# Attention over a causal mask: chunks of 64 keys in two rounds instead of tiles of 128 keys in four

## What was changed

The causal part is cut into eight chunks of 64 tokens. Now the keys are doubled and half zeroed (on GpSimd) instead of the queries: one product per chunk and pair puts the 64 keys of the even head on partitions 0 to 63 and those of the odd head on 64 to 127, for 64 queries. v must then stand in the same two halves; four DMAs per sequence move it from `vs` to `v2`, whose other parts were zeroed once. The state has seven steps instead of three, and its products with k contract over 64 rows. Scores, mask, heads and `attnT` go in two rounds of four chunks, not four of one tile, so the order of work on TensorE, VectorE and ScalarE differs too. The loop is gone: all steps are straight code.

```diff
-VZ = 48
+CH = P // 2
+CHUNKS = L // CH
+ROUNDS = T // 2
...
-    for s in range(-2, 2):
-        step(0, s)
-
-    with engine.Fori(0, (SEQS - 4) // 2) as j:
-        step(j, 2, True)
-        step(j, 3, True)
-    for s in range(SEQS - 2, SEQS + 1):
+    for s in range(-2, SEQS + 1):
...
+        vs = [sb(f"vs{i}", [P, T, 2, DH, PAIRS]) for i in range(2)]
+        v2 = [sb(f"v2_{i}", [P, CHUNKS, 2, DH, PAIRS]) for i in range(2)]
+
+        probs = [sb(f"probs{i}", [P, GROUPS, 4, KH, CH]) for i in range(2)]
+        state = sb("state", [P, CHUNKS, KH, HALF])
+        attnT = [sb(f"attnT{i}", [P, KH, 2 * P]) for i in range(2)]
...
+                def move_v(a):
+
+                    sp.wait_ge(vz_ready, a.at(T, T))
+                    for half in range(2):
+                        for slot in range(2):
+                            sp.dma_start(v2[a.parity][CH * slot:CH * slot + CH, half:CHUNKS:2, slot],
+                                         vs[a.parity][CH * half:CH * half + CH, :, slot]).then_inc(v_moved, 16)
...
-                        nc.gpsimd.tensor_tensor(v_heads(vz[a.parity], t, 0, PAIRS), v3, s3, ALU.mult) \
+                        nc.gpsimd.tensor_tensor(vs[a.parity][:, t].rearrange("p two d g -> p g two d"), v3, s3,
+                                                ALU.mult) \
...
@@ -592,7 +602,7 @@
                     if a:
                         for t in range(T):
                             take_k(a, t)
-                    if n and not b:
+                    if n:
                         rstd_1(n)
                         norm_1(n)
                     if c:
@@ -601,14 +611,8 @@
                         norm_q(a, 0)
                         norm_q(a, 1)
                     if a:
-                        take_v(a, 0)
-                        take_v(a, 1)
-                        take_v(a, 2)
-                    if n and b:
-                        rstd_1(n)
-                        norm_1(n)
-                    if a:
-                        take_v(a, 3)
+                        for t in range(T):
+                            take_v(a, t)
                     if n:
...
-                def mask(b, t):
+                def mask(b, rnd):
 
                     for g in range(GROUPS):
-                        dve.wait_ge(scored, b.at(T * GROUPS, GROUPS * t + g + 1))
+                        dve.wait_ge(scored, b.at(ROUNDS * GROUPS, rnd * GROUPS + g + 1))
                         nc.vector.tensor_tensor(
-                            probs[t % 2][:, g].rearrange("p m e l -> p (m e) l"),
...
+                            probs[rnd][:, g].rearrange("p c m l -> p (c m) l"),
+                            score[:, g].rearrange("p c m l -> p (c m) l"),
+                            causal[:].unsqueeze(1).broadcast_to([P, 4 * KH, CH]), ALU.mult).then_inc(masked, 1)
...
+                    for half, count in ((0, 4), (1, 3)):
+                        nc.vector.tensor_tensor(
+                            state[:, half:half + 2 * count:2], kv[half],
+                            quadmask[:].unsqueeze(1).unsqueeze(1).broadcast_to([P, count, KH, HALF]),
+                            ALU.mult).then_inc(kv_out, 1)
+
+                def state_sum(b, first, last):
+
+                    for i in range(first, last):
+                        if i == 1:
+                            dve.wait_ge(kv_out, b.at(2, 2))
+                        else:
+                            dve.wait_ge(state_steps, b.at(CHUNKS - 2, i - 1))
+                        nc.vector.tensor_tensor(state[:, i], state[:, i], state[:, i - 1], ALU.add) \
                             .then_inc(state_steps, 1)
-                        if t < T - 2:
...
+
+                def residual1(b, rnd):
+
+                    dve.wait_ge(wo_ready, b.at(T, 2 * rnd + 2))
+                    if rnd == 0:
                         wait_for(dve, stored, b.at(16, -16))
                         dve.wait_ge(h_ready, b.at(T, T))
-                    nc.vector.tensor_tensor(h2[b.parity][:, t, :], tok, h[b.parity][:, t, :],
+                    pair = slice(2 * rnd, 2 * rnd + 2)
+                    nc.vector.tensor_tensor(h2[b.parity][:, pair, :], tok, h[b.parity][:, pair, :],
                                             ALU.add).then_inc(h2_ready, 1)
-                    dve.wait_ge(h2_ready, b.at(T, t + 1))
-                    nc.vector.bn_stats(st2[:, t, :], h2[b.parity][:, t, :]).then_inc(stats2, 1)
+                    dve.wait_ge(h2_ready, b.at(ROUNDS, rnd + 1))
+                    for t in range(2 * rnd, 2 * rnd + 2):
+                        nc.vector.bn_stats(st2[:, t, :], h2[b.parity][:, t, :]).then_inc(stats2, 1)
...
@@ -857,52 +869,47 @@
                         nc.vector.tensor_tensor(wvb[1][:], wvb_raw, wvb[0][:], ALU.subtract).then_inc(wvb_split, 1)
                         stats_1(n)
                     if b:
+                        state_out(b)
+                        state_sum(b, 1, 3)
                         mask(b, 0)
-                        state_out(b)
+                        state_sum(b, 3, CHUNKS - 1)
                     if c:
                         y_low(c, 0)
                     if b:
                         attn_out(b, 0)
-                        mask(b, 1)
-                        residual1(b, 0)
+                    if n and not (a and is_first(a)):
+                        stats_1(n)
                     if a:
                         clamp_q(a, 0)
                         clamp_q(a, 1)
-                    if b:
-                        attn_out(b, 1)
+                    if n:
+                        shift(n, mv1, rstd1, rstd1_ready, nmr1, nmr1_ready)
+                    if b:
+                        mask(b, 1)
                     if c:
                         y_low(c, 1)
                     if b:
-                        mask(b, 2)
-                        residual1(b, 1)
-                    if n and not (a and is_first(a)):
-                        stats_1(n)
-                    if b:
-                        attn_out(b, 2)
-                    if n:
-                        shift(n, mv1, rstd1, rstd1_ready, nmr1, nmr1_ready)
-                    if b:
-                        mask(b, 3)
-                        residual1(b, 2)
+                        residual1(b, 0)
                     if a:
                         knorm_v(a)
                         beta_logits(a)
                     if n:
                         x_low(n, 0)
-                        x_low(n, 1)
                     if a:
                         beta_of(a)
                         v_factor(a)
+                    if n:
+                        x_low(n, 1)
                     if c:
                         gate_a(c)
                     if b:
-                        attn_out(b, 3)
+                        attn_out(b, 1)
...
-                def b_scores(b, t):
...
+                def b_scores(b, rnd):
+
+                    if rnd == 0:
+                        pe.wait_ge(k_halved, b.at(KH, KH))
                         wait_for(pe, out_ready, b.at(T, -T))
-                    wait_for(pe, masked, b.at(T * GROUPS, GROUPS * t))
...
+                    wait_for(pe, masked, b.at(T * 2, 4 * rnd))
+                    for c4 in range(4):
+                        ch = 4 * rnd + c4
+                        for m in range(KH):
+                            for g in range(GROUPS):
+                                rows_ = slice(GP * g, GP * g + GP)
+                                mm = nc.tensor.matmul(score[:, g, c4, m],
+                                                      keo[b.parity][rows_, m, ch].rearrange("p e l -> p (e l)"),
+                                                      qT[b.parity][rows_, m, ch * CH:ch * CH + CH],
+                                                      start=True, stop=True)
+                                if c4 == 3 and m == KH - 1:
+                                    mm.then_inc(scored, 1)
 
                 def b_kv(b):
 
-                    wait_for(pe, h2_ready, b.at(T, 0))
-                    pe.wait_ge(vz_ready, b.at(T, T - 1))
-                    for t in range(T - 1):
+                    wait_for(pe, h2_ready, b.at(ROUNDS, 0))
+                    wait_for(pe, cps_out, b.at(3, -3))
+                    pe.wait_ge(vz_ready, b.at(T, T))
+                    for t in range(T):
                         for m in range(KH):
                             for g in range(2):
-                                mm = nc.tensor.matmul(
...
+                                for half in range(2):
+                                    if 2 * t + half == CHUNKS - 1:
+                                        continue
+                                    rows_ = slice(CH * half, CH * half + CH)
+                                    mm = nc.tensor.matmul(
+                                        kv[half][HALF * g:HALF * g + HALF, t, m, :],
```

(150 more changed lines are left out.)

28 lines of the change are left out of this document (4 added, 24 removed).

## What the kernel has to compute

```python
def _L0_attn_ref(x, Wq, Wk, Wv, Wo, Wb, bb):
    ...
    q = (x @ Wq).reshape(B, L, H, Dh)
    k = (x @ Wk).reshape(B, L, H, Dh)
    v = (x @ Wv).reshape(B, L, H, Dh)
    beta = jax.nn.sigmoid(x @ Wb + bb)
    q = _l2norm(q)
    k = _l2norm(k)
    scores = jnp.einsum('blhd,bthd->bhlt', q, k)
    scores = scores * beta.transpose(0, 2, 1)[:, :, None, :]
    mask = jnp.tril(jnp.ones((L, L), dtype=scores.dtype))
    scores = scores * mask
    out = jnp.einsum('bhlt,bthe->blhe', scores, v).reshape(B, L, Dm)
    return out @ Wo
```

## Where the time went without the edit

| | before |
|---|---|
| time, median of 3 | 619.43 us (617.15 to 628.3) |
| profiled execution | 615.71 us, span 613.4 us |
| PE busy | 571.4 us (93%) |
| DVE busy | 490.9 us (80%) |
| ACT, POOL busy | 313.9 us, 256.4 us |
| chain that ended last | PE 80%, DVE 13%, ACT 3%, issue 3% |
| mean granted clock of TensorE | 0.992 |

### Its profile

The page is one execution under the profiler, slowest core; times in us unless marked ns, Lnnn a source line. Parts: engine busy times, 40 slices in busy tenths (PEclk is TensorE's granted clock), DMA queues, the critical chain, the costliest instruction groups (busy, mean ns, idle before and its releaser), DMA issues.

```text
span 613.4 us, 16676 instructions
## 1 busy us (share of the span) xinstructions
PE 571.4 (93%) x5983; PEld 462.3 (75%) x5983; DVE 490.9 (80%) x1214; ACT 313.9 (51%) x753; POOL 256.4 (42%) x340
## 2 busy tenths in 40 slices
PE   4779899999999999999999999999999999996777
PEld 4557678787878878787878878787877878784566
DVE  3448698897979798897979798897979798776653
ACT  2674745546555555546555655646564654622020
POOL 5746544537171535527072544527073452310000
PEclk9999999999999999999999999999999999997899
DMA  4100101102020200102020100102020100101011
GB/s 143 56 19 20 35 2 29 42 2 71 2 69 0 68 0 22 47 0 68 0 68 0 59 10 17 51 0 68 0 68 0 35 34 0 36 1 35 2 35 35
DMA packets 14511, 19.17 MB, mean 31 GB/s; under 512 B 2338, under 2 KB 12435, under 8 KB 14483
## 3 DMA queue, kind: packets, MB, share of 16 engines
q1 hardware_dynamic: 11410, 10.40, 5.1%
q0 software_dynamic: 3072, 8.39, 4.7%
HBM read 10.39 MB, written 8.39 MB: 31 GB/s over the span
## 4 chain that ended last, share of the span: by engine, by line
PE 80%; DVE 13%; ACT 3%; issue 3%; DMA 1%; DVEq 0%; POOL 0%; ACTq 0%; POOLq 0%
PE score L1023 11%; PE front L977 11%; PE attn L1066 10%; PE score L1127 10%; PE attn L1079 9%; PE front L990 8%; DVE probs L657 7%; PE score L1136 5%; PE attn L1060 5%; PE attn L1037 2%; PE front L962 2%; PE front L1010 1%; PE cps L1113 1%; DVE state L675 1%; PE cps L1101 1%
## 5 line engine op out<-in xcount | busy, mean ns | idle before, releaser
L657 DVE TENSOR_TENSOR probs<-score,causal 128x512 f32<-128x512 f32 x256 | 159.0, 684 | 31.4 <-PE score L1023 29.7
L423 POOL TENSOR_TENSOR vz<-vraw,vscale 128x256 f32<-128x256 f32 x64 | 44.9, 730 | 106.3 <-DVE vscale L784 106.3
L1023 PE MATMUL score<-qeo,kT 32*128 32x256 f32 x1024 | 74.3, 405 | 0.0
L1066 PE MATMUL attn<-probs,vz 128*32 128x128 f32 x2048 | 69.4, 276 | 5.0 <-DVE state L675 4.6
L368 POOL DMA_INDIRECT rows<-table_in,idx x64 | 62.3, 973 | 27.8 <-issue 14.6
L1079 PE MATMUL attn<-wo,attnT 128*128 128x256 f32 x256 | 70.0, 396 | 2.3 <-DVE attnT L668 2.3
L403 POOL TENSOR_SCALAR xn<-rows,rstd,nmr 128x256 f32<-128x256 f32 x30 | 16.3, 550 | 128.0 <-DVE nmr L808 128.0
L1066 PEld LDWEIGHTS attn<-probs,vz 128*32 128x32 f32 x2048 | 52.5, 110 | 16.6 <-issue 16.6
L1079 PEld LDWEIGHTS attn<-wo,attnT 128*128 128x128 f32 x256 | 44.8, 191 | 19.2 <-issue 12.0
L1023 PEld LDWEIGHTS score<-qeo,kT 32*128 32x128 f32 x1024 | 46.8, 186 | 12.3 <-issue 9.7
L393 POOL TENSOR_TENSOR qsq_low<-rq,qsq_high 128x512 fp32r<-128x512 f32 x32 | 40.5, 1286 | 28.2 <-ACT qsq_high L506 28.1
(11 more groups left out here) (114 smaller groups left out, 1315.4 us busy)
## 6 DMA issues: line engine op xcount, KB each, us to landing
result<-h SPq DMA_DIRECT2D x15, 512.0 KB, 2.9
rows<-table_in,idx POOLq DMA_INDIRECT x64, 2.9
result<-h SPq DMA_DIRECT2D x4, 128.0 KB, 1.8
wff_raw<-w_ff_in SPq DMA_DIRECT2D x1, 374.0 KB
vraw<-w_vb_in SPq DMA_DIRECT2D x1, 272.0 KB, 4.2
ksq<-w_q_in SPq DMA_DIRECT2D x1, 256.0 KB, 3.7
ksq<-w_k_in SPq DMA_DIRECT2D x1, 256.0 KB, 3.9
wo<-w_o_in SPq DMA_DIRECT2D x1, 256.0 KB
```

The source lines that it names most:

```text
L423: nc.gpsimd.tensor_tensor(v_heads(vz[a.parity], t, 0, PAIRS), v3, s3, ALU.mult) \
L657: nc.vector.tensor_tensor(probs[t % 2][:, g].rearrange("p m e l -> p (m e) l"), score[:, g].rearrange("p m e l -> p (m e) l"), causal[:].u ...
L1023: mm = nc.tensor.matmul(score[:, g, m].rearrange("p e l -> p (e l)"), kT[b.parity][rows_, m, t * P:t * P + P], qeo[b.parity][rows_, m, t]. ...
L1066: mm = nc.tensor.matmul(oT[GP * g:GP * g + GP, m, :], vz[b.parity][:, t, 4 * m + g, DH * odd:DH * odd + 2 * DH], probs[t % 2][:, g, m, odd ...
```

## Measured

Run time went up by 10.3%.

| | before | after |
|---|---|---|
| time, median | 619.6 us | 686.66 us (678.16 to 693.51) |
| ratio of the times | | 1.103, 95% interval 1.091 to 1.115 |
| span of the profiled execution | 613.4 us | 684.2 us |
| PE, DVE busy | 571.4, 490.9 us | 597.6, 457.8 us |
| mean granted clock of TensorE | 0.992 | 0.928 |

The change made the kernel 10% slower, by 67 us, and the time lies far outside the range of 594 to 645 us. The ratio and its interval come from the fast executions alone, so they differ a little from the quotient of the two medians, 1.108.

A forecast was written before the change was run, and what follows sets the result against it. TensorE was taken to bound a steady step (34.28 of 34.8 us busy). 16 times (-1 + 1.5 + 0.3) us, less 5 us, was summed to +8 us, about 625 us, shaded to 622 us; range 594 to 645 us.

The forecast's parts named there:

- TensorE's own work in attention: TensorE's attention matmuls per step: about 11 us today, 368 matmuls at some 27 ns, 10 us, afterwards; 1 us less.
- The rival that TensorE would pack four groups still better: Small matmuls on four groups overlap to 20 ns, attention falls over 3 us a step, about 585 us; faster by over 2%: 0.31.
- The stall of the v products on ScalarE: TensorE waits for a front bank while ScalarE does norm_1 and four norm_q passes before v: 1 to 2 us, 1.5 summed.
- The clock: TensorE's granted clock: the prediction gave it no term and counted only the stall's own length.
- The wait for the masks: VectorE's masks: halved from 256 to 128, about 5 us a sequence, mostly freeing an engine that doesn't set the pace; no wait counted.
- Straight code: All steps without the loop: step 1 cost 35.70 us against 34.80 us in the loop; a third charged, 0.3 us a step.
- The ends: The kernel's two ends, where masks are in the chain: they give back about 5 us in total.

## Review

### Why the prediction was wrong

The prediction was 622 us, with 594 to 645 us as its range, and 0.31 for a slowdown by over 2%. The kernel took 686.66 us against 619.6 us. Two terms that the sum put at nothing failed: the clock that falls behind a wait, 3.0 us a step, and a wait for the masks, 1.5 us a step. (A slip besides: 16 times 0.8 us less 5 us, added to 619.4 us, is 627 us and not 625 us; nothing hangs on it.)

**The main cause.** The new order of the work makes TensorE wait twice in each step, 1.48 us for the masks and 1.8 us for v, and in eleven of the twelve steady steps at least one of the waits was followed by a stretch in which TensorE's granted clock is 0.50 of full speed, 1.2 instead of 2.4 GHz. Moving one thing on ScalarE, the normalisation of q behind the reads of v, brought the kernel from 686.66 to 634.07 us. Keeping TensorE at work with idle transposes in the wait that was left brought it to 619.52 us, level with the 616.4 us of the kernel before in the same comparison (ratio 1.0025, interval 0.999 to 1.006). So some 52 us belong to the wait for v with the low clock that goes with it, and 15 us to the low clock after the wait for the masks. Taken in the other order, idle transposes in both waits of the changed kernel gave 33 us back (653.27 us), which is the clock, and the wait for v taken away on top gave 34 us, which is its length.

A steady step went from 34.8 to 40.7 us on the mean: 1.0 us less work for TensorE, 1.5 us of waiting for the masks, 2.1 us for v, 0.35 us of other idle time, and 3.0 us (40.74 - 37.75) of low clock. These five come to 5.95 us; the mean step grew by 5.97 us.

- **TensorE's own work in attention, 1 us less a step: right.** In a step at full clock TensorE was busy 33.28 us after (with v read first) and 34.25 us before. The prediction wanted the 368 attention matmuls at 27 ns each, 10 us; they took about 10.3 us, 28 ns each. The 64 heads matmuls of one round came 19 ns apart (1.19 us by 64), against 32 ns before, the score matmuls 30 ns apart (1.94 us by 64); the states and k by v, with over twice the matmuls, took part of it back, at some 36 ns. The rival that TensorE would pack four groups still better, at 20 ns and for 585 us, held for the heads and for nothing else. The Trainium skill, TensorEngine Tiling (Array Packing), "Key Properties", says that different tiles can load weights and multiply in parallel; the trace agrees, as the heads came 19 ns apart where one of their weight loads took 155 ns (both with v read first).
- **The stall of the v products on ScalarE, 1 to 2 us a step: right in mechanism and nearly in size.** The sum had 1.5 us. ScalarE went through the four passes on q of 0.61 to 0.63 us before it freed the bank, and TensorE stood 1.8 us; the sum of a step has 2.09 us for it.
- **The clock: no term at all, and this is the step that failed by most.** The sum treated a wait as worth its own length. The granted clock was 1.00 in the steady steps of before, where TensorE was idle for 0.5 us in 34.8 us. Afterwards a step of 41.80 us has 9.8 us at 0.50, and the same matmuls take 12.25 us instead of 8.18 us; the mean cost is 3.0 us a step. With TensorE given idle work in both waits the clock rose from 0.928 to 0.987 and the time fell from 686.66 to 653.27 us, with the later work released as late as ever. The Trainium skill, TensorE: Matmul & The Clock Gate, "A second HAM failure mode: psum-queue depth-cycling", tells of a kernel whose short idle times between groups of matmuls make the clock fall and recover over and over; the trace agrees, with clock 0.50 behind an idle time of 1.48 us. The trace of the kernel before had shown it already, in its step 14, where TensorE waits for VectorE and ScalarE:

```profile
554.09 1.17 PE L1113 MATMUL cps<-ident,aw 128*113 128x128 f32 x4 [1.62 <-DVE aw L760]
555.94 3.78 PE L1136 MATMUL score<-wb,awT 113*128 113x256 f32 x8 [0.69 <-ACT awT L521]
```

Behind waits of 1.62 and 0.69 us eight matmuls of 256 columns take 3.78 us there, 1.73 us in a steady step, and the clock from 552.9 to 560.5 us is 0.55 on average. So a wait can bring the clock down without any of the new small products.
- **The wait for the masks: no term either, missed.** The prediction counted the masks as freed time on VectorE and saw no wait there. But the order puts two masked copies of the state and two state sums ahead of the first mask, and those two sums took 2.69 us where four more took 1.25 us behind it. TensorE stood 1.48 us in each step; with the two sums left out of the work, on top of v read first, the wait was gone and the kernel took 608.69 us. The two slow sums ran beside a two-input product on GpSimd; in the last step with attention, where GpSimd is idle, the same two took 0.62 us. No run moved GpSimd's product, so its part is read from the traces alone. The Trainium skill, GPSIMD Engine Reference, "1. Specifications", says that GpSimd's SBUF interfaces are shared with VectorE, with contention when a VectorE instruction has two SBUF inputs; the sums have two, and the trace agrees.
- **Straight code, 0.3 us a step: too much.** The kernel before with its loop written out took 621.92 us, 1.005 times as long (0.9997 to 1.011). There steps 2 to 13 took 34.8 us each, as in the loop, so what makes step 1 longer isn't that it is straight code.
- **The ends, 5 us back: not in the changed kernel, and near it elsewhere only in part for the reason given.** Steps 14 and 15 took 34.2 and 27.9 us, against 35.9 and 34.0 us before, 7.7 us less, but the start up to step 2 was 6.8 us longer, so 1 us came back. With v read first and idle transposes in the wait for the masks they took 32.4 and 27.9 us, 9.5 us less, and the start was 2.8 us longer: 6.7 us back. Part of this isn't the masks, as the clock in these two steps was 0.91 and 0.94 in the kernel before.

Put together, at full clock and without the wait for v a step takes 35.6 us against 34.8 us: 1 us less work, 1.8 us more idle time (2.35 against 0.52 us). With the wait for v gone and the clock held, the design came out even. What made it 10% slower is an order on two other engines, and a clock that answers to idle time.

### What to carry to other kernels

When TensorE is busy nearly all the time, here 34.25 of 34.77 us, price a new wait with what can follow it: with v read first, a wait of 1.5 us cost another 1.4 us (37.0 us steps) or 4.1 us (39.7 us steps) wherever the clock fell behind it. Look for such a place in the trace that you have: any wait of TensorE with a low granted clock behind it. After merging rounds, walk through each in-order engine and ask what stands ahead of the one instruction that frees TensorE's next bank; here moving four instructions was worth 52 of 67 us. Ask as well what runs on the neighbouring engine at that time: an instruction put ahead of the critical one can take several times as long as elsewhere. A few idle transposes in a wait that can't be removed are a cheap way to tell the cost of the clock from that of the wait.

### What the runs showed of the hardware

- The mask wait of 1.5 us did not always bring the clock down. With v read first, seven of twelve steady steps held 1.00 through it (35.6 to 36.3 us) and five fell (39.70 us, clock 0.87 in one). With the wait for v there too, the clock fell behind the mask wait in ten of twelve. Which steps fall isn't explained by anything in the order of work, as that is the same in each.
- The clock fell after the v wait too: at 299.5 to 303.8 us it stood at 0.60 on average, although the products there were large ones (of 128, 272 and 374 columns).
- A VectorE sum of 128x128 took 0.31 us with GpSimd at rest (1.25 us by 4) and 1.35 us beside its two-input product (2.69 us by 2).
- The transposes of the identity that filled the waits held the granted clock at 1.00 in every steady step with v read first, where without them it fell in five of twelve.
